# Graph attention on unnormed rows, its scale put on afterwards, and last norms in four units of eight blocks

**Profile.** One profiled execution on the slowest core, in us unless ns is written; L12 is line 12 of the kernel. 1 busy time (PEld: TensorE's weight loads), 2 busy tenths in 40 slices (PEclk: granted clock), 3 DMA queues, 4 the chain that ended last, 5 costly groups with the idle time before them and its releaser, 6 DMA issues.

```text
span 1075.9 us, 11968 instructions
## 1 busy us (share of the span) xinstructions
PE 936.1 (87%) x4288; PEld 456.5 (42%) x4288; DVE 487.3 (45%) x1340; ACT 264.1 (25%) x716; POOL 73.8 (7%) x88
## 2 busy tenths in 40 slices
PE   5899999999998888997987899999999999999400
PEld 3465665566654424342322353444434444334200
DVE  6777764665631424345356422432124211544457
ACT  4566665555534202220000031100000000011000
POOL 4000000000000000000000010012102200000172
PEclk9999999999999888998998899999999999989755
DMA  9999999999999889999999989999989998993021
GB/s 292 387 404 406 405 412 414 410 412 413 411 419 417 321 340 344 403 403 397 387 387 405 406 339 408 422 368 356 349 289 369 365 345 313 391 422 140 21 45 29
DMA packets 115503, 375.64 MB, mean 349 GB/s; under 512 B 19376, under 2 KB 19440, under 8 KB 87664
## 3 DMA queue, kind: packets, MB, share of 16 engines
q1 hardware_dynamic: 102256, 297.81, 72.9%
q10 hardware_dynamic: 9216, 67.11, 14.9%
q0 software_dynamic: 3968, 9.90, 3.1%
HBM read 305.59 MB, written 69.21 MB: 348 GB/s over the span
## 4 chain that ended last, share of the span: by engine, by line
PE 64%; DMA 20%; DVE 7%; SPq 4%; issue 2%; POOL 2%; ACT 1%; POOLq 0%; DVEq 0%; ACTq 0%
PE pe_far L735 23%; DMA arena<-in_adj_dram 19%; PE pe_near L738 13%; PE pe_turn L708 6%; PE pe_rows L814 4%; PE pe_far L778 3%; PE pe_turn L758 3%; PE pe_turn L790 2%; PE pe_far L738 2%; PE pe_more L778 2%; SPq L622 2%; POOL vectors L681 2%; PE pe_near L758 2%; SPq L615 2%; PE pe_more L708 1%
## 5 line engine op out<-in xcount | busy, mean ns | idle before, releaser
L735 PE MATMUL pe_far<-arena,vectors 128*128 128x512 f32 x672 | 295.4, 593 | 0.6 <-DVE vectors L1525 0.5
L738 PE MATMUL pe_near<-arena,vectors 128*64 128x512 f32 x880 | 215.1, 617 | 7.9 <-ACT half_sums L1088 5.0
L1265 DVE MAX8 top<-arena 128x8 f32<-128x512 f32 x256 | 158.2, 680 | 98.7 <-DMA arena<-in_adj_dram 97.6
L735 PEld LDWEIGHTS pe_far<-arena,vectors 128*128 128x128 f32 x672 | 124.5, 190 | 142.1 <-issue 140.8
L1063 ACT ACTIVATE arena<-pe_turn 128x512 f32<-128x512 f32 x240 | 137.2, 595 | 142.2 <-PE pe_turn L708 141.5
L708 PE MATMUL pe_turn<-ident,arena 128*128 128x128 f32 x960 | 124.3, 281 | 24.4 <-DMA arena<-in_adj_dram 24.4
L708 PEld LDWEIGHTS pe_turn<-ident,arena 128*128 128x128 f32 x960 | 108.5, 144 | 68.9 <-DMA arena<-in_adj_dram 40.9
L738 PEld LDWEIGHTS pe_near<-arena,vectors 128*64 128x64 f32 x880 | 56.7, 139 | 114.2 <-issue 89.0
L671 POOL DMA_INDIRECT pulled_sums<-in_adj_dram,cut_no_u x32 | 30.5, 953 | 820.6 <-DVE vectors L1258 600.8
L1512 DVE TENSOR_TENSOR sums<-pe_far,sums 64x512 f32<-64x512 f32 x14 | 9.6, 683 | 150.4 <-PE pe_far L735 150.4
L790 PE MATMUL pe_turn<-arena,vectors 128*64 128x512 f32 x224 | 51.5, 598 | 6.6 <-DMA arena<-in_adj_dram 6.5
(11 more groups left out here) (154 smaller groups left out, 690.3 us busy)
## 6 DMA issues: line engine op xcount, KB each, us to landing
arena<-turned_scratch SPq DMA_DIRECT2D x153, 1024.0 KB, 8.3
arena<-in_adj_dram SPq DMA_DIRECT2D x128, 1024.0 KB, 16.5
turned_scratch<-arena ACTq DMA_DIRECT2D x64, 1024.0 KB, 7.8
vectors<-in_x_dram SPq DMA_DIRECT2D x8, 128.0 KB, 12.0
feats_scratch<-below SPq DMA_DIRECT2D x8, 128.0 KB, 2.7
out_dram<-shared SPq DMA_DIRECT2D x3, 256.0 KB, 2.6
pulled_sums<-in_adj_dram,cut_no_u POOLq DMA_INDIRECT x32, 6.9
vectors<-feats_scratch,neighbour_u POOLq DMA_INDIRECT x32, 2.5
```

Of the source, the lines that this page charges most:

```text
L735: ins = pe.matmul(bank[:, :], vectors[:, k * PB + b, slot:slot + 2, :].rearrange("p a f -> p (a f)"), tile, start=(first and b == 0), stop ...
L738: ins = pe.matmul(bank[side(b), :], vectors[:, k * PB + b, slot, :], tile, start=(first and b < 2), stop=(last and b >= 2))
L1265: ins = dve.max(top8[:, m, :], slot_of(SLOT[square])[:, m, :])
```

**Timings so far.**

| | us |
|---|---|
| median of 3 runs | 1077.59 (1070.05 to 1077.94) |
| the profiled execution | 1077.7 |
| its span | 1075.9 |
| TensorE busy | 936.1 (87%) |
| VectorE busy | 487.3 (45%) |
| ScalarE busy | 264.1 (25%) |
| GpSimd busy | 73.8 (7%) |
| store of a unit of 8 blocks, 256 KB, issue to landing | 2.6 (median of 3) |
| copy of one panel's attention terms by VectorE | 0.22 |

**Reference program.**

```python
x = _layernorm(x + _L2_gnn_ref(x, adj, L2_gnn_weight), axis=-1)   # Chebyshev filter, K = 4
x = _layernorm(x + _L3_gnn_ref(x, adj, ...), axis=-1)             # graph attention
# in _L3_gnn_ref:
feats = (X @ W).reshape(-1, H, D)                                 # H = D = 8
a_self = jnp.einsum('nhd,hd->nh', feats, att_self)
a_neigh = jnp.einsum('nhd,hd->nh', feats, att_neigh)
scores = jax.nn.leaky_relu(a_self.T[:, :, None] + a_neigh.T[:, None, :], negative_slope=0.2)
attn = jax.nn.softmax(scores + (-10000000000.0 * (1.0 - A))[None, :, :], axis=-1)
out = jax.nn.relu(jnp.einsum('hij,jhd->ihd', attn, feats) + bias)
def _layernorm(x, axis=-1, eps=1e-05):
    m = jnp.mean(x, axis=axis, keepdims=True)
    v = jnp.var(x, axis=axis, keepdims=True)
    return (x - m) / jnp.sqrt(v + eps)
```

**Modification.** Four things change:

- The added rows are kept unnormed in one of two buffers, and the flip reads them as soon as they are added. The norm's mean is taken out by the weights: a centering matrix (identity minus 1/64 within each half) is multiplied into the attention weights once, at the start of the second hop.
- VectorE computes each row's inverse root into `spread` as before, and multiplies the projected features and attention terms by it on their way out of PSUM; ScalarE no longer takes the features.
- The normed rows, which the last residual needs, are scaled in place; for the last panel this comes behind its features.
- The last norms run in four units of 8 blocks, before in units of 8, 8, 8, 4, 2 and 2.

```diff
-LAST_NORMS = [range(0, 8), range(8, 16), range(16, 24), range(24, 28), range(28, 30), range(30, 32)]
+LAST_NORMS = [range(0, 8), range(8, 16), range(16, 24), range(24, 32)]
...
+        def unnormed_of(i):
+            return second_hop[:, :, :] if ROW_ORDER[CHEB3].index(i) % 2 else spare[:, 0, :, :]
...
             t1_rows(0)
+            pe.matmul(pe_turn[0][:, 0:2 * (F + 2 * H)], center[:, :], gat_w[:, :, :].rearrange("p h w -> p (h w)"),
+                      start=True, stop=True).then_inc(centered, 1)
...
             def flip_y3(i):

-                pe.wait_ge(y3_ready, ROW_ORDER[CHEB3].index(i) + 1)
+                pe.wait_ge(rows_taken, ROWS_NO["f3", i] + 1)
...
-                    two = vectors[:, i * PB + 2 * c, 0:2, :].rearrange("p h f -> p (h f)")
+                    two = unnormed_of(i)[:, 2 * c:2 * c + 2, :].rearrange("p h f -> p (h f)")
...
+            act.wait_ge(centered, 1)
+            act.activation(gat_w[:, :, :].rearrange("p h w -> p (h w)"), pe_turn[0][:, 0:2 * (F + 2 * H)], ACT.Copy)\
+                .then_inc(center_taken, 1)
...
-                for j in cheb3_due(p, FEATS_AFTER):
-                    act.wait_ge(rows_filled, ROWS_NO["feats", j] + 1)
-                    act.activation(rows_of(feats, j), pe_rows[:, :, 0:F], ACT.Copy).then_inc(feats_taken, 1)
...
             def norm_filtered(i):
...
-                need(dve, y3_ready, ROW_ORDER[CHEB3].index(i))
-                work = work_of(PB)
-                dve.tensor_tensor(work, pe_rows[:, :, 0:F], rows_of(filtered, i), ALU.add).then_inc(rows_taken, 1)
+                if n >= 2:
+                    dve.wait_ge(flip_filled, FLIP_NO["y3", ROW_ORDER[CHEB3][n - 2]] + 1)
+                need(dve, y3_ready, n)
+                rows, to, square = unnormed_of(i), y3_of(of_panel(i)), spare[:, 1, :, :]
+                total, scale = rowsum[:, 0:PB], spread[:, of_panel(i)]
+                dve.tensor_tensor(rows, pe_rows[:, :, 0:F], rows_of(filtered, i), ALU.add).then_inc(rows_taken, 1)
                 dve.wait_ge(rows_taken, ROWS_NO["f3", i] + 1)
-                norm(PB, y3_of(of_panel(i))).then_inc(y3_ready, 1)
+                link(dve.tensor_reduce(total, rows, X, ALU.add))
+                link(dve.scalar_tensor_tensor(to, two_by_two(wide(total, PB)), -1.0 / F, two_by_two(rows), ALU.mult, ALU.add))
+                link(dve.tensor_tensor(two_by_two(square), to, to, ALU.mult))
+                link(dve.tensor_reduce(total, square, X, ALU.add))
+                v = root_x[:, 0:PB]
+                link(dve.tensor_scalar(v, total, 1.0 / F, EPS, ALU.mult, ALU.add))
+                inverse_root(scale, v, root_t[:, 0:PB])
+                if n < PANELS - 1:
+                    scale_y3(i)
+
+            def scale_y3(i):
+                to = y3_of(of_panel(i))
+                dve.tensor_tensor(to, to, two_by_two(wide(spread[:, of_panel(i)], PB)), ALU.mult).then_inc(y3_ready, 1)
...
-            def take_att(i):
-
-                dve.wait_ge(feats_taken, ROW_ORDER[CHEB3].index(i) + 1)
-                dve.tensor_copy(att[:, :, of_panel(i), :].rearrange("p s b h -> p b s h"),
-                                pe_rows[:, :, F:F + 2 * H].rearrange("p b (s h) -> p b s h", s=2)).then_inc(rows_taken, 1)
+            def take_feats(i):
+
+                dve.wait_ge(rows_filled, ROWS_NO["feats", i] + 1)
+                scale = spread[:, of_panel(i)]
+                dve.tensor_tensor(rows_of(feats, i), pe_rows[:, :, 0:F], wide(scale, PB), ALU.mult).then_inc(feats_taken, 1)
+                dve.tensor_tensor(att[:, :, of_panel(i), :].rearrange("p s b h -> p b s h"),
+                                  pe_rows[:, :, F:F + 2 * H].rearrange("p b (s h) -> p b s h", s=2),
+                                  scale.unsqueeze(2).to_broadcast([P, PB, 2 * H]).rearrange("p b (s h) -> p b s h", s=2),
+                                  ALU.mult).then_inc(rows_taken, 1)
...
                 for i in cheb3_due(p, 1):
                     norm_filtered(i)
                 for i in cheb3_due(p, FEATS_AFTER):
-                    take_att(i)
+                    take_feats(i)
...
             dve.wait_ge(rows_taken, ROWS_NO["feats", ROW_ORDER[CHEB3][-1]] + 1)
+            scale_y3(ROW_ORDER[CHEB3][-1])
```

More of the change, by code:

```diff
@@ L385, in build @@
         second_hop = sb("second_hop", [P, PB, F])
+        center = wb[:, W_H1A, :]
         spare = sb("spare", [P, 2, PB, F])
+        spread = sb("spread", [P, BLOCKS])
         wide_spare = half_sums[:, :, :].rearrange("p a (b f) -> p a b f", f=F)
@@ L459, in build @@
         cut_read = sem("cut_read")
+        centered = sem("centered")
+        center_taken = sem("center_taken")
         feats_taken = sem("feats_taken")
@@ L975, in feats_of @@
                 next_rows(("feats", i))
+                pe.wait_ge(center_taken, 1)
                 pe.wait_ge(flip_taken, FLIP_NO["y3", i] + 1)
@@ L1324, in stack_weights @@
                                            spare[half, 0, 0:2, :].rearrange("p s (h d) -> p s h d", h=H), X, ALU.add))
-                dve.memset(rowsum[:, 0:1], 0.0).then_inc(stack_ready, 1)
+                link(dve.memset(center[:, :], 0.0))
+                for h in range(2):
+                    mark(dve.memset(center[side(h), side(h)], -1.0 / F))
+                join()
+                dve.tensor_tensor(center[:, :], center[:, :], ident[:, :], ALU.add).then_inc(stack_ready, 1)
             def add_halves(stage, i):
@@ L1543, in norm_filtered @@
             def norm_filtered(i):
+                n = ROW_ORDER[CHEB3].index(i)
                 dve.wait_ge(rows_filled, ROWS_NO["f3", i] + 1)
                 dve.wait_ge(rows_taken, ROWS_NO["t2", i] + 1)
-                need(dve, y3_ready, ROW_ORDER[CHEB3].index(i))
-                work = work_of(PB)
-                dve.tensor_tensor(work, pe_rows[:, :, 0:F], rows_of(filtered, i), ALU.add).then_inc(rows_taken, 1)
-                dve.wait_ge(rows_taken, ROWS_NO["f3", i] + 1)
-                norm(PB, y3_of(of_panel(i))).then_inc(y3_ready, 1)
+                if n >= 2:
[4 more added lines that the diff above has]
+                dve.tensor_tensor(rows, pe_rows[:, :, 0:F], rows_of(filtered, i), ALU.add).then_inc(rows_taken, 1)
+                dve.wait_ge(rows_taken, ROWS_NO["f3", i] + 1)
+                link(dve.tensor_reduce(total, rows, X, ALU.add))
[10 more added lines that the diff above has]
+                dve.tensor_tensor(to, to, two_by_two(wide(spread[:, of_panel(i)], PB)), ALU.mult).then_inc(y3_ready, 1)
             def sum_third(i):
@@ L1593, in last_norm @@
                 need(dve, out_ready, n)
+                dve.wait_ge(y3_ready, PANELS)
                 blocks = LAST_NORMS[n]
```

**Forecast.** The prediction took a serial chain of small steps after the matrix stream to set the end; gathers 1.0 us earlier and a unit of eight ending 5.3 us sooner, with small corrections, gave about 5.5 us: 1072.0 us, range 1065.5 to 1076.5.

**After the run.** Change in run time: -0.71%.

| | us |
|---|---|
| kernel before, median of 16 runs | 1071.59 (1067.17 to 1077.94) |
| changed kernel, median of 16 runs | 1063.97 (1060.64 to 1071.20) |
| ratio | 0.9929, 95% interval 0.9909 to 0.9949 |
| profiled execution of the changed kernel | 1061.11, span 1059.3 |

The change takes about 0.7%, 7.6 us of 1071.59, with an interval from 5.5 to 9.8 us. The median of the kernel before, over more runs, is 6.0 us lower than the 1077.59 of its first three.

A forecast was written before the change was run, and what follows sets the result against it.

The forecast's parts named there:

- Merged units: Last norms at the kernel's end: units of 4, 2 and 2 blocks, 15.0 us, become one of eight taking 7.6 us.
- The wait in front of the merged unit: Before the unit of eight: the 32nd gather lands 4.7 us behind its start, as the 24th did, near 1061.0 us.
- an earlier landing: At the last gather, before the unit of eight: data landing sooner than forecast may add a microsecond to the gain.
- The rows' change: End of third Chebyshev stage: flip no longer waits for the norm, but the bank frees late; store and gathers start 1.0 us earlier.
- The predicted time: Whole kernel: 1072.0 us, range 1065.5 to 1076.5, from a sum of about 5.5 us gained.
- the outcome it called most likely, within 1%: Whole kernel: time within 1% of before, chance 0.82; faster by over 1% had 0.13, slower by over 1% 0.05.
- The strongest way to a slower kernel: Seven panels before the last: features wait for VectorE's scale, TensorE waits some 2 us more at each, ending at about 1086 us.

**Why the prediction was right and wrong.**

**The main cause of the measured gain.** The kernel became 0.7% faster (ratio 0.9929, 0.9909 to 0.9949) because the last norms of units of 4, 2 and 2 blocks, serial on VectorE at the very end, became one unit of eight. With that one line changed alone the kernel took 0.993 of the time before (0.9908 to 0.9952), and the stretch from the last filter projection (TensorE's, of the last panel of the third Chebyshev hop) to the end shrank from 72.1 to 67.1 us. With the changed rows alone, and the old units, the time was 0.9991 (0.9967 to 1.0015) and that stretch 70.5 us.

**Merged units, forecast as the 15.0 us of the last three units turned into 7.6 us for one of eight, behind a wait for the last gather.** Right in mechanism. The unit of eight took 7.45 us. A unit of two had taken 4.7 us, because its chain of small operations for the inverse root is as long as that of a unit of eight (0.16 to 0.17 us each, whether on 2 or 8 columns), and because a wide operation costs 0.29 us on 128 elements, 0.43 on 256 and 0.69 on 512: four times the data for 2.4 times the time. From the kernel before, the first product of its last but one unit, a small operation of that unit, and the first product of its last unit:

```profile
1063.60 0.29 DVE L1597 TENSOR_TENSOR half_sums<-vectors,per_row 128x128 f32<-128x128 f32 x1
...
1066.15 0.16 DVE L1231 TENSOR_TENSOR root_t<-root_y 128x2 f32<-128x2 f32 x1
...
1068.31 0.29 DVE L1597 TENSOR_TENSOR half_sums<-vectors,per_row 128x128 f32<-128x128 f32 x1
```

From the changed kernel, the first product of the unit of eight and the like small operation:

```profile
1048.82 0.69 DVE L1635 TENSOR_TENSOR half_sums<-vectors,per_row 128x512 f32<-128x512 f32 x1 [2.94 <-DMA vectors<-feats_scratch,neighbour_u]
...
1053.78 0.17 DVE L1242 TENSOR_TENSOR root_t<-root_y 128x8 f32<-128x8 f32 x1
```

The Trainium skill, page "VectorE: DVE Perf Modes", section "The TRN2 errata — SBUF-src ops pay a fixed extra latency per instruction", says that such an operation has a fixed cost that a large tile pays once and many small ones pay each, and gives (N + 151) / 0.96 ns for an fp32 addition of two tensors. Estimated by that formula 128, 256 and 512 elements take 291, 424 and 691 ns, and the rows of this case agree.

**The wait in front of the merged unit, forecast as 4.7 us from the start of the 32nd gather.** The size was off: the unit started 3.21 us behind it. The 4.7 us were one row, that of the 24th gather, whose wait does not repeat: from its start to the first product behind it, it was 4.5 to 4.7 us in three traces of the kernel before, 3.4 and 3.9 us in two of the changed kernel, and with the merged units alone 3.0 us, as here:

```profile
1047.93 0.95 POOL L681 DMA_INDIRECT vectors<-feats_scratch,neighbour_u  x1 [0.31 <-issue]
...
1050.94 0.69 DVE L1597 TENSOR_TENSOR half_sums<-vectors,per_row 128x512 f32<-128x512 f32 x1 [4.13 <-DMA vectors<-feats_scratch,neighbour_u]
```

Each time eight more gathers stood behind it, so these are not enough to explain the 4.7 us; why the wait varies stays open. The forecast had itself allowed that an earlier landing might add a microsecond. Of these 1.5 us, 0.5 was lost on the way: the gathers began 1.05 us earlier, but the 32nd started 52.0 us behind the last filter projection where it had been 52.6, because more of the single gathers took up to 1.4 us in place of 0.94. The stretch from that projection to the end came out 6.5 us shorter where 5.5 was forecast.

**The rows' change, forecast to give only 1.0 us because VectorE frees the bank late.** Right. The flip moved beside the norm, yet the last projection to attention features waited for the PSUM bank that all projections share, which still held the features of the panel before, until VectorE had the whole norm behind it. The projection started 6.38 us behind the last filter projection where it had been 7.52, and the first gather 11.1 us behind it where it had been 12.16. When VectorE took those features out in the middle of the norm, the projection started at 3.56 us, the scale became what the end waits for, and the stretch fell by a further 2.1 us, to 63.6, in the one trace of that kernel. Its time, 0.9913 of the kernel before (0.9881 to 0.9945), is not apart from that of the change as it stands.

**The predicted time, 1072.0 us with a range from 1065.5 to 1076.5.** Wrong: 1063.97 us. The step that failed is the first term of the sum, the 1077.59 us from which 5.5 were taken. It was a median of three runs that spread from 1070.05 to 1077.94, and the same kernel took 1071.59 over 16 runs. From there the same 5.5 us give 1066.1, within the range; as a ratio the forecast was 1072.0 / 1077.59 = 0.9948, just inside the measured interval, and the outcome it called most likely, within 1%, came true, as it rests on the change and not on the start. From 1077.59 the range lets the change be worth 1.1 to 12.1 us, but from the fastest of the three runs in view, 1070.05, the same 5.5 us give 1064.6, below it: the range made room for the change and too little for the starting point. What lies ahead of the last filter projection ended anywhere from 996.3 to 1003.7 us in three traces of the kernel before. With that start, the change at its measured worth, 6.5 us by the traces or 7.6 by the times, would have given 1071.1 or 1070.0, inside the range; the misses in the change itself were the smaller ones.

**The strongest way to a slower kernel, TensorE waiting some 2 us at each of seven panels for features that leave only with the scale.** It did not happen. The stretch from the first to the last addition of filtered rows in the third hop was 70.0 us in the first trace of the changed kernel, the same as in two traces of the kernel before. Before the last panel's own flip and projection, the first trace of either kernel shows TensorE waiting for VectorE three times in that stretch and the step behind it, 0.5 us each.

**A clock that the change seemed to have saved.** In the first pair of traces, one of either kernel, that stretch was 73.0 us before and 70.0 after. In both kernels TensorE stands still for 2.37 us at the same point, and in some executions its granted clock is halved behind it (0.51, that is 1.2 of 2.4 GHz), so that the projection and the products that follow take 1.94 and 5.9 us and not 1.07 and 3.65. Two further traces of the kernel before showed 70.0 us, and a second one of the changed kernel 73.0. So the 3 us of the first pair belong to the execution and not to the change; whether the fall is as frequent in both kernels eight traces can't say. The Trainium skill, page "TensorE: Matmul & The Clock Gate", section "Part 1: The HAM clock gate", calls the effect run-variable at the start of a kernel: the same kernel then shows different numbers of slow products. The traces here show the like in the middle of one.

**What to carry to other kernels.**

At the end of a kernel, where nothing else runs, count the operations of the serial chain and not their bytes: here one unit behind the last arrival took 7.45 us where three, each with the same chain of small operations, took 15.0. When a step is moved out of a chain, look for what else its successor needs, here a bank whose last reader stood behind the same norm in VectorE's order; moving that reader took a further 2.1 us from the end of the one trace taken of it. And when single executions vary by more than the change, forecast the ratio, put the spread of the start into the range, and read the gain from a stretch that repeats: here the stretch from the last filter projection to the end repeats within 0.2 us, while what lies ahead of it varies by 10 us.

**What the runs showed of the hardware.**

In the stretch of added rows of the third hop, TensorE has one long stop, ahead of the fourth panel's filter projection, of 2.36 to 2.38 us in all eight traces. Behind it the granted clock fell in three and stayed full in five, with both outcomes in the kernel before and in the changed one. The stretch, 70.0 us in the five, was 3.0 us longer in the two where the clock was at half at once, and 1.5 us longer in the third.

At the end of the kernel the last projection to attention features ran at half clock (granted 0.50, 2.00 us) behind a stop of 3.46 us. With VectorE's taking of the panel before moved into the norm it ran at full clock (1.00, 1.12 us) behind a stop of 0.62 us. The stretches of these two projections, the changed kernel first: bounds and length in us, busy time of TensorE, its weight loads, VectorE, ScalarE and GpSimd, then the granted clock, DMA share and GB/s.

```profile
999.90:1002.00 2.10, 2.00 (x8) 1.78 (x8) 0.02 (x1) 0.00 (x0) 0.00 (x0) 0.50 0.27 62
1002.90:1004.20 1.30, 1.12 (x8) 0.97 (x8) 1.13 (x7) 0.00 (x0) 0.00 (x0) 1.00 0.34 78
```

So freeing the bank earlier brought 0.9 us that had not been expected; it stayed hidden, because the scale was later still.

The 32nd gather's data set VectorE going 3.2 to 3.3 us behind the gather's start in all four traces in which it was waited for. SyncE waited 2.2 us for the store of eight blocks at the end and 1.7 us for that of two, but the span ended 3.03 and 2.99 us behind VectorE's last product.
